# Which rows of a batch share a partition: neighbouring rows instead of rows 128 apart, in a decoder layer

## The diff under test

A batch's rows are divided the other way round between the partitions and the tiles. Before, partition p held rows p, 128 + p (and 256 + p, 384 + p of the context); after it, rows 2p and 2p + 1 of x, and rows 4p to 4p + 3 of the context. The store takes the same layout back. SBUF tiles, engine instructions, waits and the order of issue are the same; x and the output now lie in DRAM as 1 KB for each partition and batch, the context as 2 KB.

```diff
             def load_rows(b, parity):
...
-                sp.dma_start(x_sb[:, parity], x[bass.ds(b, 1)].rearrange("a (t p) d -> p (a t) d", p=P)
+                sp.dma_start(x_sb[:, parity], x[bass.ds(b, 1)].rearrange("a (p t) d -> p (a t) d", p=P)
                              ).then_inc(load_x[parity], 16)
...
             def load_context(b, parity):
...
-                sp.dma_start(c_sb[:, parity], ctx_in[bass.ds(b, 1)].rearrange("a (t p) d -> p (a t) d", p=P)
+                sp.dma_start(c_sb[:, parity], ctx_in[bass.ds(b, 1)].rearrange("a (p t) d -> p (a t) d", p=P)
                              ).then_inc(load_c[parity], 16)
...
-            out_v = out.rearrange("b (t p) d -> p (b t) d", p=P)
+            out_v = out.rearrange("b (p t) d -> p b t d", p=P)
             for n in range(CHUNKS):
                 sp.wait_ge(y_done, n + 1)
-                sp.dma_start(out_v[:, 4 * n:4 * (n + 1), :], y_sb[:, n]).then_inc(stored, 16)
+                sp.dma_start(out_v[:, 2 * n:2 * n + 2], y_sb[:, n].rearrange("p (b t) d -> p b t d", t=QT)).then_inc(stored, 16)
             sp.wait_ge(stored, 16 * CHUNKS)
```

## The computation

```python
x = x + _L0_attn_ref(_layernorm(x, axis=-1), ...)       # 16 heads of 64, softmax over the 256 rows of the batch
x = x + _L0_xattn_ref(ctx_1024, ctx_1024, _layernorm(x, axis=-1), ...)  # one head of 128, softmax over 512 context rows
x = x + _L0_ffn_ref(_layernorm(x, axis=-1), ...)        # 128 -> 512 -> 128; activations rounded with one scale from their maximum
return x
```

## Where the time went without the edit

| | before |
|---|---|
| time, median of 3 runs | 391.14 us (390.55 to 391.16) |
| time of the profiled execution | 391.19 us |
| its span in the trace | 389.4 us |
| PE busy | 374.9 us (96%) |
| DVE busy | 321.7 us (83%) |
| ACT busy | 255.9 us (66%) |
| DMA packets | 12310, 7.50 MB; 1280 under 512 B, 11264 under 2 KB |
| queue q1 (nearly all loads and stores) | 5.9% of 16 engines' span |
| store of one chunk, x4 | 256 KB, 2.9 us from issue to landing (median) |
| load of a batch of x / of the context | 128 KB, 2.8 us / 256 KB, 2.9 us |
| granted TensorE clock | full in all 40 slices |

### One profiled run, no edit

The page is one execution under the profiler, slowest core; times in us unless marked ns, Lnnn a source line. Parts: engine busy times, 40 slices in busy tenths (PEclk is TensorE's granted clock), DMA queues, the critical chain, the costliest instruction groups (busy, mean ns, idle before and its releaser), DMA issues.

```text
span 389.4 us, 9043 instructions
## 1 busy us (share of the span) xinstructions
PE 374.9 (96%) x3012; PEld 287.2 (74%) x3012; DVE 321.7 (83%) x776; ACT 255.9 (66%) x805; POOL 164.0 (42%) x179
## 2 busy tenths in 40 slices
PE   8899999999999999999999999999999999988974
PEld 8678787778778777787777877877778877766422
DVE  3898889869997799869996899769986998756994
ACT  3876666766777566666676677657765677625664
POOL 2665544534554355524554355444552444401000
PEclk9999999999999999999999999999999999999999
DMA  7500000001000010001000100001000000000003
GB/s 236 156 15 2 2 0 2 3 3 40 2 3 1 9 33 0 0 0 40 0 0 0 40 0 0 0 0 40 0 0 0 27 2 3 0 2 0 2 0 108
DMA packets 12310, 7.50 MB, mean 19 GB/s; under 512 B 1280, under 2 KB 11264, under 8 KB 12288
## 3 DMA queue, kind: packets, MB, share of 16 engines
q1 hardware_dynamic: 11856, 6.69, 5.9%
q10 hardware_dynamic: 432, 0.52, 0.4%
HBM read 6.16 MB, written 1.05 MB: 19 GB/s over the span
## 4 chain that ended last, share of the span: by engine, by line
PE 84%; DVE 7%; ACT 4%; issue 3%; POOL 1%; POOLq 0%; DVEq 0%; ACTq 0%
PE o_bank L483 16%; PE turned_bank L474 15%; PE score L464 14%; PE acc_bank L490 7%; PE side_bank L447 4%; PE q_bank L447 4%; PE q_bank L449 4%; PE q_bank L448 3%; PE side_bank L541 3%; PE side_bank L448 3%; PE side_bank L449 3%; DVE h_max L1243 2%; ACT prob L743 2%; PE score L593 2%; PE side_bank L537 2%
## 5 line engine op out<-in xcount | busy, mean ns | idle before, releaser
L1287 POOL TENSOR_TENSOR prob<-prob,rinv 128x512 f32<-128x512 f32 x128 | 133.0, 1045 | 155.9 <-DVE rinv L926 155.6
L743 ACT ACTIVATE prob<-score,negmax 128x256 f32<-128x256 f32 x252 | 116.9, 472 | 51.5 <-DVE negmax L922 51.4
L922 DVE TENSOR_REDUCE negmax<-score 128x2 f32<-128x512 f32 x126 | 86.2, 685 | 17.8 <-PE score L464 16.7
L929 DVE COPY pT<-turned_bank 128x512 f32<-128x512 f32 x124 | 84.5, 682 | 10.6 <-PE turned_bank L474 10.2
L474 PE MATMUL turned_bank<-ident,prob 128*128 128x128 f32 x496 | 77.9, 280 | 1.1 <-DVE pT L929 1.1
L483 PE MATMUL o_bank<-pT,v_sb 128*64 128x256 f32 x512 | 69.4, 392 | 0.6 <-ACT oT L734 0.6
L474 PEld LDWEIGHTS turned_bank<-ident,prob 128*128 128x128 f32 x496 | 55.1, 141 | 9.9 <-POOL prob L1287 1.3
L743 ACT ACTIVATION_READ_ACCUMULATOR prob<-score,negmax 128x1 f32 x252 | 51.3, 204 | 0.0
L914 DVE TENSOR_TENSOR q_lo<-q_bank,q_hi 128x512 fp32r<-128x512 f32 x63 | 43.1, 686 | 7.9 <-ACT q_hi L734 6.6
L483 PEld LDWEIGHTS o_bank<-pT,v_sb 128*64 128x64 f32 x512 | 31.1, 136 | 20.7 <-issue 8.3
L464 PE MATMUL score<-q_hi 64*128 64x256 f32 x252 | 42.2, 330 | 1.3 <-ACT prob L743 1.2
(11 more groups left out here) (230 smaller groups left out, 620.8 us busy)
## 6 DMA issues: line engine op xcount, KB each, us to landing
c_sb<-in_ctx_dram SPq DMA_DIRECT2D x8, 256.0 KB, 2.9
x_sb<-in_x_dram SPq DMA_DIRECT2D x8, 128.0 KB, 2.8
out_dram<-xn_all SPq DMA_DIRECT2D x4, 256.0 KB, 2.9
big<-in_L_attn_wk_dram ACTq DMA_DIRECT2D x2, 256.0 KB, 4.7
big<-in_L_attn_wq_dram SPq DMA_DIRECT2D x2, 256.0 KB, 5.2
big<-in_L_attn_wv_dram SPq DMA_DIRECT2D x2, 256.0 KB, 5.9
wo_sb<-in_L_attn_w_out_dram SPq DMA_DIRECT2D x1, 512.0 KB, 7.4
w_sb<-in_L_ffn_w_dram SPq DMA_DIRECT2D x2, 256.0 KB, 4.5
```

Of the source, the lines that this page charges most:

```text
L743: last = nc.scalar.activation(prob[:, slot, t, :], banks[r][:, t * S:(t + 1) * S], ACT.Exp, bias=negmax[:, slot, t:t + 1], scale=1.0, accu ...
L922: nc.vector.tensor_reduce(negmax[:, slot], banks[r][:].rearrange("p (t k) -> p t k", k=S), X_AXIS, ALU.max, negate=True).then_inc(max_done, 1)
L929: nc.vector.tensor_copy(pT[:, slot].rearrange("p k q -> p (k q)"), bank[:]).then_inc(pT_done, 1)
L1287: nc.gpsimd.tensor_tensor(prob[:, slot], prob[:, slot], rinv[:, slot].unsqueeze(2).to_broadcast([P, QT, S]), ALU.mult).then_inc(prob_done, 1)
```

## Timing with the edit

Change in run time: -0.24%.

The kernel with the change takes 389.89 us (median of 8 runs, 389.69 to 390.61); the kernel before, in as many, 391.15 us (390.55 to 391.45). The ratio is 0.9976, 95% interval 0.9967 to 0.9984, so the change takes off 0.94 us (0.63 to 1.29 of 391.15). The difference of the medians is larger, 1.26 us. The profiled execution took 390.02 us and its span is 388.2 us, 1.2 us less than before. The packets fell from 12310 to 7191 for the same 7.50 MB.

A forecast was written before the change was run, and what follows sets the result against it. The prediction took DMA to set the time only in the first 4.5 us and last 3.7 us, PE in between. It summed 391.14 - 0.6 - 0.1 = 390.45 us and forecast 390.4 us, range 389.9 to 391.1 us.

The forecast's parts named there:

- The drain: End of the kernel: 1 KB pieces move the four stores at 346 GB/s, taking 0.6 us off, bound 0.9 us.
- The start: First x load: 8 pieces of 1 KB per engine take 0.38 us instead of 0.45, up to 0.1 us off.
- The middle: Between the first 4.5 us and the last 3.7 us: PE is the limit, so fewer, larger pieces change nothing.
- strongest danger: Batches: earlier landings shift their start against waits between engines, losing 0.5 to 1 us, ending near 391.9; slower chance 0.07.
- The sum: Whole kernel: 391.14 - 0.6 - 0.1 = 390.45 us; chances: faster by over 0.2% 0.43, within 0.50, slower 0.07.

## Looking back

### Why the prediction was right in the main and wrong in one term

The change makes the last transfers and the first one of the kernel shorter, and nothing between them counts. **The main cause of the gain is the drain of the four stores**: with 1 KB pieces they move at 334 to 349 GB/s instead of 283 to 293, DMA engines full in both, and the end comes 0.64 us sooner after the last residual add (3.79 instead of 4.43 us). With the stores changed alone the kernel took 390.37 us against 391.25, a ratio of 0.9981 (0.9972 to 0.9990), 0.74 us off, where the whole change takes off 0.94 us (ratio 0.9976).

**The drain.** The prediction had it right in kind and size. It read from two windows that the store was bound by what the DMA engines move, not by the latency of one transfer; drew a line through the time of a 512-byte and of a 2 KB piece; got 346 GB/s for 1 KB; and priced the end at 0.6 us. Measured: 349 GB/s in the full window, 0.64 us in the trace. The price of a piece came out too: 28 ns and 47 ns were forecast, and the median piece of the stores took 27 ns at 512 bytes and 46 ns at 1 KB. In all six traces with 512-byte stores their pieces move for 3.79 to 3.81 us, in the two with 1 KB stores for 3.19 and 3.21 us. The Trainium skill, page "DMA: Bandwidth & Descriptors", section Specifications, puts the smallest transfer for line rate at 512 bytes. By that rule the old pieces were large enough and the drain would have stayed as it was; here 512-byte pieces with full engines made at most 293 GB/s and 1 KB pieces 349, so the measurement decides against the rule as a promise of full rate.

**The start.** This is the term that was mis-sized. The prediction took only the shorter transfer of the first x into account, with the DMA engines at full rate: 0.38 instead of 0.45 us, and it wrote up to 0.1 us. The landing came 0.43 us earlier in the two traces (DVE starts at 4.04 instead of 4.47 us). In the time, the first x changed alone gave 390.88 us against 391.25, 0.37 us between the medians and a ratio of 0.9992 (0.9983 to 1.0001); with three warm-up matmuls fewer in both kernels it gave again 0.37 us by the medians (390.94 to 390.57), 0.20 us by the ratios. Neither is clear of its noise by itself, but the two agree, and the stores alone and the first x alone add up to 0.74 + 0.31 = 1.05 us, near the 0.94 us of the whole. What the forecast missed is that the pieces of x don't move at full rate. By the packet records 256 pieces of 512 bytes are spread over 2.09 to 2.11 us in three traces, 128 pieces of 1 KB over 1.80 to 1.91 us and 512 pieces of 256 bytes over 2.38 us, while each engine is busy with x for only 0.43 to 0.72 us; so halving their number saves 0.2 to 0.3 us and not 0.07. Of the 0.43 us between the two traces 0.29 is this spread, 0.04 is an earlier first piece (1.79 instead of 1.83 us), and 0.10 lies between the last piece and DVE's start. A fourth trace with 512-byte pieces doesn't fit (first piece at 2.75 us, spread over 1.70 us), and why the pieces are spread out so far stays open.

**The middle.** The prediction said that fewer pieces change nothing there, and named as its strongest danger that earlier landings would shift the batches against each other and cost 0.5 to 1 us. (Its 391.9 us for that case adds the cost to the kernel before and leaves out its own gain of 0.7 us; with it the case ends at 390.9 to 391.4 us.) The stretch from the first scores to the scale before the second quantisation took 364.84 us in both kernels. With all loads enlarged except the first x, the kernel took 390.95 us against 390.73 (ratio 1.0005, 0.9996 to 1.0014), so they gain at most 0.16 us. The first was right as far as this resolves it, and the danger didn't come: the start moved by 1.07 us and the stretch stayed the same.

**The sum.** 391.14 - 0.6 - 0.1 is 390.44 us and not the 390.45 that was written. 390.4 us was forecast with 389.9 to 391.1; the median is 389.89 us, at the low end, and the ratio puts the change at 391.14 x 0.9976 = 390.2 us. A change of less than 0.2% was held a little more likely (0.50) than a gain above it (0.43); measured is 0.24%, with 0.16 to 0.33%, so on which side of that line it lies isn't settled. What the forecast lacked is the start.

**What the two traces alone would have told wrongly.** Their first scores are 1.07 us apart, which invites the reading that the earlier x gained all that. But PE begins the kernel with matmuls that only warm it up, and their weight loads take 333 ns at first and 192 ns later. In the trace before that step came at about 7.2 us, and PE was still in its warm-up 0.9 us after the normalised rows were ready; in the trace after it came at about 4.75 us, and PE was done 0.1 us behind the rows. 0.63 us of the 1.07 us is this. The step moved between executions: with 512-byte pieces it came at about 5.4, 6.0, 7.1 and 7.2 us, with 256-byte pieces at 5.2 and with 1 KB pieces at 4.7, 4.7 and 5.5 us. The Trainium skill, page "TensorE: Matmul & The Clock Gate", section "Part 1: The HAM clock gate", says that the number of slow matmuls at the start differs from run to run of one kernel. The eight traces, each of another kernel with the same first 14 records on PE, are in line with it. That the earlier x brings the step forward isn't what they show: in the six traces in which x had landed by 4.5 us, PE's weight loads start at the same instants to 0.02 us until the step, so the earlier landing had changed nothing in PE's timing by then, and the step still came anywhere from 4.7 to 7.2 us. Near the end the granted clock fell to 0.50 (1.2 GHz) for about three microseconds in four of the eight traces, the kernel after and three others, two of which had the first x in pieces of 512 or 256 bytes; it made the stretch from the scale before the second quantisation to the first residual add 6.69 to 6.82 us long instead of 6.29 and took back 0.51 us of the start's shift in the trace after. It isn't the change's either: 10 of 33 runs of the kernel before have the mean granted clock of these traces (0.993 or 0.994), at a median of 391.42 us, against 391.12 us in the other 23. None of the 11 runs with the stores alone and none of the 11 with the first x alone have it. Against those 23 their gains in the mean are 0.71 and 0.30 us, against all 33 they are 0.78 and 0.37 us, so the low clock makes up about 0.07 us of either.

### What to carry to other kernels

Where the last thing a kernel does is to store, look at the DMA share and the GB/s of the last microseconds: full engines at a rate below that of loads with longer pieces say that longer pieces can help (here from 283 to 293 GB/s up to 334 to 349), and laying neighbouring rows on one partition costs no engine any work if the computation doesn't care for their order. The same change in the middle of this kernel, where PE sets the time, was worth at most 0.16 us. For differences of a microsecond cut both traces at common marks and add up the stretches, so that what the warm-up and the clock did in one execution isn't booked on the change.

### What the runs showed that was not expected

- The first load of 128 KB landed at 4.04 to 4.12 us with one 1 KB piece for each partition, at 4.35 to 4.81 us with two of 512 bytes and at 4.66 us with four of 256 bytes, all issued at 0.74 or 0.75 us (read from DVE's start on it). The 4.81 us belong to a trace in which its pieces started 0.9 us later than in the seven others.
- The 365 us from the first scores to `h_scale`, full of waits between four engines, repeat to 0.05 us in the traces of all eight kernels. The first scores, in contrast, start anywhere from 10.97 to 12.17 us, and the stretch from `h_scale` to the residual add, untouched by every edit, takes 6.29 to 6.82 us.
- The weight loads of the warm-up matmuls take 333 ns before a step and 192 ns after it, and the granted clock reads 1.00 on both sides.
- The landing of the first half of the value weights was at 7.45 us in the trace before and at 8.9 us in one with only the warm-up shortened; behind a shortened warm-up it was this load that held the first scores (12.17 us).
